# Second block of a fused four-layer kernel: channel-major gating, a gate behind the rows, and a centring matrix

## What was changed

Four things change in the arithmetic of the second block. The gates are made channels x tokens, with the bias inside the sigmoid; the input gate meets k*v after the turn, and the output gate meets the rows after the turn, where the second norm's weight and bias ride on ScalarE's copy out of PSUM. The memory is turned back by a product with a matrix that takes off each group's mean. q is not divided by its length; instead the second norm's epsilon is multiplied by the length squared (as k's, floored). The shared expert uses SiLU instead of a tanh with a halved weight. The tables of turns and banks are new for the whole kernel.

```diff
 DUE: every list of turns is replaced; two of them
-    "proj": "469 459 470 471 485 490 488 486 498 501 497 503 525 524 523 521",
+    "proj": "471 466 469 470 491 490 488 492 495 500 497 499 524 522 523 521",
-    "scaled": "356 378 358 381 412 429 408 427 430 447 433 448 476 505 478 503",
+    "scaled": "354 372 355 370 386 408 389 407 412 427 411 428 453 475 448 473",
...
     def rows(k, b):
...
+            pe.wait_ge(*s.last("scaled", [(b, half, 1) for half in PAIRS]))
...
     def out(k, b, i):
...
+            pe.wait_ge(*(at("gate_rows", b) if k == 1 else at("rowed", k, b)))
...
-    def gate(b, tt):
-        to = bank("gate", b, tt)
+    def gate(b, n):
+        to = bank("gate", b, n)
...
-        products(to[:, :], [(m.conv[b % 2][:, kc, tt * P:(tt + 1) * P], m.wgates[:, kc, :]) for kc in range(KC)]).then_inc(*s.done("gate"))
+        products(to[:, :], [(m.wgates[:, kc, n * P:(n + 1) * P], m.conv[b % 2][:, kc, :]) for kc in range(KC)]).then_inc(*s.done("gate"))
...
     def mem_turn(b, half):
...
-                made = turn(to[:, n * C + kc * P:n * C + (kc + 1) * P], m.memT[b % 2][:, kc, tt * P:(tt + 1) * P], m.ident)
+                made = mm(to[:, n * C + kc * P:n * C + (kc + 1) * P], m.memT[b % 2][:, kc, tt * P:(tt + 1) * P], m.centre[:, :], start=True, stop=True)
...
     def half(k):
-        dve.wait_ge(*s.loaded("rest1" if k == 1 else "shared3"))
+        dve.wait_ge(*s.loaded("shared3"))
...
-    def gate_out(b, tt):
-        to = bank("gate", b, tt)
-        dve.wait_ge(*at("gate", b, tt))
-        dve.wait_ge(*s.loaded("vec1"))
-        fresh1(b)
-        if b >= 2:
-            dve.wait_ge(*s.last("finish", [(b - 2, half_, 1) for half_ in PAIRS]))
-        V.tensor_tensor(m.gates[b % 2][:, tt, :], to[:, :], m.gate_bias[:, :], ALU.add).then_inc(*s.done("gate_out"))
...
     def norm_sum(b):
...
-        V.tensor_reduce(norms[:, :, :, :].rearrange("p s t h -> p t s h"), m.qk_sq[b % 2][:, :, :].rearrange("p t (s h d) -> p t s h d", s=2, d=D), AX.X, ALU.add).then_inc(*s.done("norm_sum"))
+        V.tensor_reduce(norms[:, :, :, :].rearrange("p s t h -> p t s h"), m.qk_sq[b % 2][:, :, :].rearrange("p t (s h d) -> p t s h d", s=2, d=D), AX.X, ALU.add).then_inc(*dve.up())
+        dve.wait_ge(*dve.own())
+        V.tensor_scalar(norms[:, 0, :, :], norms[:, 0, :, :], 1e-24, EPS, ALU.max, ALU.mult).then_inc(*s.done("norm_sum"))
...
     def norm_inv(b):
-        norms = m.norms[b % 2]
+        keys_ = m.norms[b % 2][:, 1, :, :]
...
-        V.tensor_scalar(norms[:, :, :, :], norms[:, :, :, :], 1e-12, None, ALU.max).then_inc(*dve.up())
-        dve.wait_ge(*dve.own())
-        V.reciprocal(norms[:, :, :, :], norms[:, :, :, :]).then_inc(*s.done("norm_inv"))
+        V.tensor_scalar(keys_, keys_, 1e-12, None, ALU.max).then_inc(*dve.up())
+        dve.wait_ge(*dve.own())
+        V.reciprocal(keys_, keys_).then_inc(*s.done("norm_inv"))
...
     def flow(b):
-        to = m.inflow[b % 2]
+        grouped = m.inflow[b % 2][:, :, :].rearrange("p t (h d) -> p (t h) d", d=D)
...
+        dve.wait_ge(*at("norm_inv", b))
+        V.tensor_tensor(grouped, grouped, m.norms[b % 2][:, 1, :, :].rearrange("p t h -> p (t h)").unsqueeze(2).to_broadcast([P, TT * H, D]), ALU.mult).then_inc(*s.done("flow"))
...
+    def admitted(b):
+        to, gate_ = bank("inflow_turn", b), m.gates[b % 2][:, 0:KC, :]
+        dve.wait_ge(*at("inflow_turn", b))
...
-        V.tensor_tensor(to[:, :, :], to[:, :, :], m.gates[b % 2][:, :, 0:C], ALU.mult).then_inc(*dve.up())
-        dve.wait_ge(*at("norm_inv", b))
-        dve.wait_ge(*dve.own())
-        grouped = to[:, :, :].rearrange("p t (h d) -> p (t h) d", d=D)
-        V.tensor_tensor(grouped, grouped, m.norms[b % 2][:, 1, :, :].rearrange("p t h -> p (t h)").unsqueeze(2).to_broadcast([P, TT * H, D]), ALU.mult).then_inc(*s.done("flow"))
...
-    def q_norm(b):
-        dve.wait_ge(*at("norm_inv", b))
-        q = m.qkv[b % 2][:, :, 0:C].rearrange("p t (h d) -> p t h d", d=D)
-        V.tensor_tensor(q, q, m.norms[b % 2][:, 0, :, :].unsqueeze(3).to_broadcast([P, TT, H, D]), ALU.mult).then_inc(*s.done("q_norm"))
+        V.tensor_tensor(gate_, to[:, :, :], gate_, ALU.mult).then_inc(*s.done("admitted"))
...
     def scan(b, kc):
-        to = bank("inflow_turn", b)
-        dve.wait_ge(*at("inflow_turn", b))
+        dve.wait_ge(*at("admitted", b))
...
-        V.tensor_tensor_scan(m.memT[b % 2][:, kc, :], m.gamma[b % 2][:, kc, :], to[:, kc, :], 0.0, ALU.mult, ALU.add).then_inc(*s.done("scan"))
+        V.tensor_tensor_scan(m.memT[b % 2][:, kc, :], m.gamma[b % 2][:, kc, :], m.gates[b % 2][:, kc, :], 0.0, ALU.mult, ALU.add).then_inc(*s.done("scan"))
...
-    def centre(b, half_, last):
+    def centre(b, half_):
...
-        if last:
-            dve.wait_ge(*at("finish", b, half_, 0))
-            dve.wait_ge(*at("q_norm", b))
-            V.tensor_tensor(m.inflow[b % 2][:, part, :], m.normed[b % 2][:, part, :], m.qkv[b % 2][:, part, 0:C], ALU.mult).then_inc(*dve.up())
-            dve.wait_ge(*dve.own())
-        else:
-            dve.wait_ge(*at("mem_out", b, half_))
-            if b >= 2:
-                dve.wait_ge(*at("rows", 1, b - 2))
+        dve.wait_ge(*at("finish", b, half_))
+        V.tensor_tensor(m.inflow[b % 2][:, part, :], m.normed[b % 2][:, part, :], m.qkv[b % 2][:, part, 0:C], ALU.mult).then_inc(*dve.up())
+        dve.wait_ge(*dve.own())
...
     def spread(b, half_, last):
...
-        V.tensor_scalar(small("var"), small("var"), 1.0 / D, EPS, ALU.mult, ALU.add).then_inc(*s.done("spread"))
+        if last:
+            floor = m.norms[b % 2][:, 0, 2 * half_:2 * half_ + 2, :].rearrange("p t h -> p (t h)")
+            V.scalar_tensor_tensor(small("var"), small("var"), 1.0 / D, floor, ALU.mult, ALU.add).then_inc(*s.done("spread"))
+        else:
+            V.tensor_scalar(small("var"), small("var"), 1.0 / D, EPS, ALU.mult, ALU.add).then_inc(*s.done("spread"))
...
-    def finish(b, half_, last):
+    def finish(b, half_):
...
-        bias = (m.gn_b if last else m.mn_b)[:, :].unsqueeze(1).to_broadcast([P, 2, C])
...
-        dve.wait_ge(*at("weighted", b, half_, last))
-        V.tensor_tensor(normed, normed, bias, ALU.add).then_inc(*(dve.up() if last else s.done("finish")))
-        if last:
-            dve.wait_ge(*at("gate_sig", b, half_))
-            dve.wait_ge(*dve.own())
-            V.tensor_tensor(normed, normed, m.gates[b % 2][:, part, C:2 * C], ALU.mult).then_inc(*s.done("finish"))
+        dve.wait_ge(*at("weighted", b, half_))
+        V.tensor_tensor(normed, normed, m.mn_b[:, :].unsqueeze(1).to_broadcast([P, 2, C]), ALU.add).then_inc(*s.done("finish"))
...
+    def gate_rows(b):
+        rows_ = m.rowsT[1][:, :, :]
+        dve.wait_ge(*at("rowed", 1, b))
+        dve.wait_ge(*at("gate_sig", b, 2))
+        dve.wait_ge(*at("gate_sig", b, 3))
+        V.tensor_tensor(rows_, rows_, m.gates[b % 2][:, KC:2 * KC, :], ALU.mult).then_inc(*s.done("gate_rows"))
...
     def shared_out(k, b, c):
         if k == 1:
-            V.scalar_tensor_tensor(h, h, 1.0, to[0:n_rows, 0, :], ALU.add, ALU.mult).then_inc(*dve.up())
-            dve.wait_ge(*dve.own())
...
     def rowed(k, b):
...
+        if k == 1:
...
+            for kc in range(KC):
+                A.activation(m.rowsT[1][:, kc, :], to[:, kc, :], ACT.Identity, bias=m.gn_b[:, kc:kc + 1], scale=m.gn_w[:, kc:kc + 1]).then_inc(*(s.done("rowed") if kc else act.up()))
+            return
...
-    def gate_sig(b, half_):
-        g = m.gates[b % 2][:, 2 * half_:2 * half_ + 2, :]
...
-        A.activation(g, g, ACT.Sigmoid).then_inc(*s.done("gate_sig"))
+    def gate_sig(b, n):
+        to = bank("gate", b, n)
...
+        fresh1(b)
+        if b >= 2:
+            act.wait_ge(*(s.last("scan", [(b - 2, kc) for kc in range(KC)]) if n < KC else at("gate_rows", b - 2)))
+        A.activation(m.gates[b % 2][:, n, :], to[:, :], ACT.Sigmoid, bias=m.gate_bias[:, n:n + 1]).then_inc(*s.done("gate_sig"))
...
     def norm_root(b):
-        norms = m.norms[b % 2][:, :, :, :]
+        norms = m.norms[b % 2][:, 1, :, :]
...
     def mem_out(b, half_):
...
-        A.copy(m.inflow[b % 2][:, 2 * half_:2 * half_ + 2, :], to[:, :].rearrange("p (t c) -> p t c", t=2)).then_inc(*s.done("mem_out"))
+        if b >= 2:
...
+        A.copy(m.normed[b % 2][:, 2 * half_:2 * half_ + 2, :], to[:, :].rearrange("p (t c) -> p t c", t=2)).then_inc(*s.done("mem_out"))
...
     def shared_tanh(k, b, c):
...
-        A.activation(m.shared_h[k][0:n_rows, c, :], to[0:n_rows, 0, :], ACT.Tanh, scale=0.5).then_inc(*s.done("shared_tanh"))
+        h = m.shared_h[k][0:n_rows, c, :]
+        if k == 1:
+            A.activation(h, to[0:n_rows, 0, :], ACT.Silu).then_inc(*s.done("shared_tanh"))
+        else:
+            A.activation(h, to[0:n_rows, 0, :], ACT.Tanh, scale=0.5).then_inc(*s.done("shared_tanh"))
...
-    def weighted(b, half_, last):
-        pool.wait_ge(*at("scaled", b, half_, last))
+    def weighted(b, half_):
```

(172 more changed lines are left out.)

## The program it belongs to

```python
x_conv = silu(causal_depthwise_conv(x, conv_w) + conv_b)
q = l2norm((x @ Wq.T).reshape(B, T, 16, 16))      # t / max(|t|, 1e-12)
k = l2norm((x @ Wk.T).reshape(B, T, 16, 16))
v = (x @ Wv.T).reshape(B, T, 16, 16)
input_gate = sigmoid(x_conv @ Wig.T + b_ig)
gamma = sigmoid(x_conv @ Wg.T + b_g)              # one per head
mem[t] = gamma[t] * mem[t-1] + input_gate[t] * k[t] * v[t]
mem_n = group_norm(mem, mn_w, mn_b, 16 groups, eps 1e-5)
out = group_norm(mem_n * q, gn_w, gn_b, 16 groups, eps 1e-5)
out = out * sigmoid(x_conv @ Wog.T + b_og) @ Wo.T
# beside it: x + top-2 of 16 experts(x) + (silu(x Ws1) * (x Ws3)) Ws2
```

## Baseline

| | |
|---|---|
| time, median of 3 | 1364.27 us |
| the profiled execution | 1363.54 us, span 1362.2 us |
| PE busy (matmul) | 1214.3 us, 89% of the span |
| DVE busy | 975.4 us, 72% |
| ACT busy | 658.8 us, 48% |
| POOL busy | 423.3 us, 31% |
| mean granted TensorE clock | 0.945 of full speed |

### Its profile

How to read it: one execution, slowest core, us unless ns; L and a number is a source line. 1 busy time by engine, 2 the same in 40 slices (tenths; PEclk the granted TensorE clock), 3 DMA queues, 4 the chain that set the end, 5 groups by cost and what they waited for, 6 DMA issues and landing times.

```text
span 1362.2 us, 19768 instructions
## 1 busy us (share of the span) xinstructions
PE 1214.3 (89%) x7753; PEld 796.7 (58%) x7772; DVE 975.4 (72%) x1840; ACT 658.8 (48%) x961; POOL 423.3 (31%) x402
## 2 busy tenths in 40 slices
PE   1789999999999776699689999999899899989998
PEld 0568777677655333355337888888446445545544
DVE  8977466776758998986378663548976878767671
ACT  4345565765665464445113241321484385276373
POOL 5455540034003140531444330235213323321320
PEclk9879999999999788899858999999799899999999
DMA  6200000002140000016412300001500100100110
GB/s 179 97 1 1 1 1 2 2 1 72 45 131 32 0 32 0 32 62 217 151 50 42 34 22 1 0 1 24 120 1 1 47 1 2 47 0 1 49 45 16
DMA packets 31436, 53.24 MB, mean 39 GB/s; under 512 B 4880, under 2 KB 19440, under 8 KB 30576
## 3 DMA queue, kind: packets, MB, share of 16 engines
q1 hardware_dynamic: 27264, 41.02, 9.5%
q0 software_dynamic: 4080, 10.97, 3.6%
HBM read 44.03 MB, written 10.52 MB: 40 GB/s over the span
## 4 chain that ended last, share of the span: by engine, by line
PE 61%; DVE 21%; issue 7%; ACT 6%; POOL 3%; DMA 2%; DVEq 0%; POOLq 0%; ACTq 0%
PE pair L646 20%; PE bank L646 16%; PE bank L734 6%; PE pair L702 5%; PE pair L722 4%; DVE max L1142 3%; PE pair L684 3%; ACT probs L1649 2%; PE pair L692 1%; PE pair L713 1%; DMA gathered<-outbox,slots 1%; POOL gathered L2004 1%; DVE xn L1061 1%; PE bank L742 1%; PE pair L915 1%
## 5 line engine op out<-in xcount | busy, mean ns | idle before, releaser
L1142 DVE TENSOR_REDUCE max<-pair 128x2 f32<-128x1024 f32 (+3 forms) x256 | 254.5, 1020 | 95.9 <-PE pair L692 51.5
L1649 ACT ACTIVATE probs<-pair 128x1024 f32<-128x1024 f32 (+3 forms) x256 | 212.7, 867 | 93.0 <-PE pair L692 53.6
L702 PE MATMUL pair<-ks,qs 50*128 50x512 f32 (+3 forms) x512 | 113.6, 460 | 17.9 <-DVE max L1142 5.9
L1962 POOL TENSOR_TENSOR h_low<-hidden,h_high 128x512 fp32r<-128x512 f32 x64 | 83.1, 1303 | 147.1 <-ACT h_high L1684 146.9
L734 PE MATMUL bank<-probs,v 128*32 128x512 f32 (+3 forms) x1024 | 114.0, 524 | 1.6 <-ACT probs L1649 1.4
L722 PE MATMUL pair<-qs,ks 52*128 52x512 f32 (+3 forms) x512 | 106.5, 435 | 5.9 <-ACT qs L1637 2.2
L2022 POOL TENSOR_TENSOR h<-mix_h,h 128x512 bf16<-128x512 f32 x48 | 55.7, 1172 | 133.2 <-DVE mix_h L1546 71.2
L702 PEld LDWEIGHTS pair<-ks,qs 50*128 50x128 f32 x512 | 49.7, 194 | 74.7 <-DVE max L1142 28.3
L722 PEld LDWEIGHTS pair<-qs,ks 52*128 52x128 f32 x512 | 47.4, 185 | 75.2 <-issue 19.6
L1676 ACT ACTIVATE hidden<-pair 128x512 f32<-128x512 f32 x64 | 37.6, 597 | 93.7 <-PE pair L646 78.0
L1192 DVE SCALAR_TENSOR_TENSOR hidden<-hidden,pair 128x512 f32<-128x512 f32 x64 | 43.6, 681 | 44.0 <-ACT hidden L1676 43.8
(11 more groups left out here) (334 smaller groups left out, 2993.6 us busy)
## 6 DMA issues: line engine op xcount, KB each, us to landing
expert_in<-in_experts_in SPq DMA_DIRECT2D x16, 352.0 KB, 4.7
expert_out<-in_experts_out SPq DMA_DIRECT2D x16, 256.0 KB, 5.7
h<-comb SPq DMA_DIRECT2D x4, 1024.0 KB, 5.1
tern_raw<-in_ffn_in SPq DMA_DIRECT2D x8, 256.0 KB, 3.6
x<-in_x SPq DMA_DIRECT2D x4, 512.0 KB, 5.7
inbox<-zeros SPq DMA_DIRECT2D x4, 512.0 KB, 6.3
tokens<-inbox SPq DMA_DIRECT2D x16, 128.0 KB, 3.1
outbox<-expert_y SPq DMA_DIRECT2D x16, 128.0 KB, 3.1
```

Source lines behind the costliest of these rows:

```text
L702: made = mm(to[:, hh, 0:n], m.qs[g % 2][r0:r0 + AUG + 2, p, qt * P:(qt + 1) * P], m.ks[g % 2][r0:r0 + AUG + 2, p, 0:n], start=True, stop=k ...
L1142: V.tensor_reduce(m.max[:, g % 2, qt, 2 * p:2 * p + 2], to[:, :, 0:n], AX.X, ALU.max).then_inc(*s.done("top"))
L1649: A.activation(m.probs[(2 * kt + p) % 4][:, :, q0:T], to[:, :, q0:T], ACT.Exp, scale=0.25).then_inc(*s.done("exp"))
L1962: Q.tensor_tensor(m.h_low[k][:, j, :], m.hidden[k][j % 2][:, :], m.h_high[k][:, j, :].bitcast(F32), ALU.subtract).then_inc(*s.done("low"))
```

## Measured

Run time went down by 1.5%.

The kernel after takes 1343.65 us (median of 4 runs, 1339.80 to 1345.55) for 1364.30 us before: a ratio of 0.9846 with a 95% interval of 0.9829 to 0.9864. That is 20.7 us less, outside the noise and in the range that was given. The profiled execution of the kernel after is the shortest of its runs: 1339.8 us, span 1338.5 us.

A forecast was written before the change was run, and what follows sets the result against it. VectorE was taken to bound the second block's recurrence, with TensorE next. Some 40 us net off VectorE, two thirds counted, gave 27 us less than before: 1337 us, range 1322 to 1352.

The forecast's parts named there:

- VectorE sets the pace in the recurrence: Second block's recurrence, 440 to 600 us: VectorE busy 148.6 of 160 us, TensorE 120.2, so less VectorE work shortens it.
- The change takes a net 40 us off VectorE: Second block: 45.0 us of VectorE work removed, 4.9 added for the turned rows, leaving VectorE about 108 us.
- TensorE is the next bound: Second block's recurrence: TensorE's 120 us allow at most 40 us gain, less because part of its work waits for the chain.
- two thirds of 40 us: Share of the recurrence's possible gain counted as reaching the kernel time: 27 us.
- The new tables move the other stages little: Outside the second block: the new tables were expected to change the other stages little; no size was given.
- the way to the other side: Other stages, bound by TensorE: new order costs 2.5% of 1200 us, 30 us, kernel ends at 1367; slower given 0.04.
- The product that centres adds a few us to TensorE: Second block: the matrix product that centres was expected to add a few us to TensorE.
- ScalarE takes bias and weight in passes that it made anyway: Second block: ScalarE takes bias and weight in existing passes, with 78 us free there.

## Looking back

### Why the prediction came out as it did

The forecast was 1337 us, 27 us less, with a range of 1322 to 1352; measured were 1343.65 us, 20.7 less. The main cause of the gain is VectorE's lighter load in the second block's recurrence, in an order that was laid out for it: between the first gate product and the first expert product VectorE's busy time went from 182.5 to 145.1 us and the stretch from 201.5 to 163.2. When 56 multiplications whose result nobody reads were put back on VectorE, its busy time in that stretch rose by 26.5 us, the stretch by 25.6 us, and the kernel took 1366.7 us, 23 more. So two thirds of the stretch's gain went when some 70% of what VectorE had been relieved of came back.

- *VectorE sets the pace in the recurrence.* Right: with the work put back each us of VectorE's busy time cost the stretch 0.97 us, or 0.78 us for each us of instructions added, since instructions overlap.
- *The change takes a net 40 us off VectorE.* Nearly: over the whole kernel its busy time fell by 36.8 us (975.4 to 938.6), 3 us less than that.
- *TensorE is the next bound, so that two thirds of 40 us, 27 us, come.* The share of two thirds was mis-sized: the stretch gave 38.3 us, nearly the whole of the 40 named as the limit. One reason is that TensorE's busy time, taken as fixed, held time at half clock, granted when TensorE idled behind VectorE (it was 0.50 from 528 to 536 us, in and behind a wait of 6.9 us for a step of VectorE). Over the whole stretch the clock was 0.90 before, about 40 us at half speed, and 0.98 after, about 7 us, and TensorE's busy time fell from 158.0 to 148.1 us, so that it still had 15 us free in a stretch of 163.2 instead of 5. With VectorE's work put back the clock fell to 0.94. No run changed the clock alone, so how many of the missed 11 us are the clock's is not shown. The Trainium skill, in "TensorE: Matmul & The Clock Gate", Part 1, says that the clock is a gate with a full and a half rate that is opened by TensorE's own activity. The trace agrees in this stretch: the clock fell in the long waits, and TensorE was busy for 78% of the time at 0.90 and for 91% at 0.98.
- *The new tables move the other stages little.* Wrong, and it is the step that failed. Outside the recurrence the profiled execution got 14.6 us longer. The kernel after with the tables of before behind the last expert product took 1328.0 us, 15.7 us less than with its own, and the kernel before with the new tables there took 1376.5 us, 11.2 us more. With the old tables behind the experts the change is therefore worth 37 us, not 20.7.
- *An order that costs more elsewhere was named as the way to the other side.* It was given 30 us, enough to undo the whole gain. It is real, and was 11 to 16 us.
- *The product that centres adds a few us to TensorE.* Right: 8.3 us for the 5.6 of the turn that it replaces.
- *ScalarE takes bias and weight in passes that it made anyway.* Not quite: its busy time in the stretch rose from 102.8 to 111.0 us, 5.1 of these 8.2 for 34 table loads (which make a set of functions ready) in place of 30, and TensorE now waits 4.9 us there for the sigmoids. Each load took 1283 ns. The Trainium skill gives the same figure for every set of functions, in "ScalarE: Activation LUTs", section "What ACT_TABLE_LOAD costs", and the trace agrees.

So the mechanism in the recurrence was right, but the total came near by luck, because two errors cancelled: 11 us too little for the recurrence, and 11 to 16 us behind it that were not counted. The forecast also said nothing on a condition that the runs point to, that the gain needs an order made for the new steps. With the new arithmetic in the order of before, and the new steps put where their inputs are ready, the kernel took 1375.5 us: VectorE had its 145 us of work, and idled 68 us in a stretch of 213.5. With the same arithmetic and the same tables behind the experts, but the new order up to them, it took 1328.0 us. Part of these 47 us is the way in which the steps were put in: the same rule applied to the kernel after cost 11.8 us (1355.5 us, 38 table loads in the stretch for 34), and in the old order it made 45. How much of the rest is the old order's is open. The old arithmetic in the new order, its steps put in by the same kind of rule, took 1432.0 us, with 229.0 us in the stretch: no gain there either.

Left open: what the last 2 to 7 us of the recurrence's 38.3 are, whether VectorE's work acts there as load or as part of each sequence's chain, how the old order would do with the new steps well placed, and which of the new tables' choices behind the experts cost 5 us of the fourth block at the same clock.

### What to carry to other kernels

When the busiest engine of a stretch is relieved, do not take the next engine's busy time as the floor before looking at its granted clock: part of that busy time may be half clock earned by waiting, and goes away with the wait. In a kernel with fixed lists per engine, lighter work can bring nothing when the new steps stand in the wrong places. And an order made anew for the whole kernel has to be judged stretch by stretch: keep the old tables where the arithmetic has not changed, here worth another 16 us. When a sum of instruction times is set against a change of busy time, check that both count overlapping instructions the same way: here the one price per us is 0.78 and the other 0.97.

### What was not expected of the hardware

- Steps moved by a few places on two engines cost much: with 38 places of ScalarE's list and 10 of VectorE's changed, and the same work but for 4 more table loads (5.1 us of ScalarE), the recurrence went from 163.2 to 174.9 us and the clock in it from 0.98 to 0.95.
- A fourth block that TensorE keeps busy for 92% of the time (281.4 of 306.4 us, 291.2 of 317.7) still had clocks of 0.96 and 0.92: the mean busy share of a stretch did not tell its clock.
- Runs of one kernel spread more here than the 0.04% of the first three of before: the kernel with VectorE's work put back ranged from 1362.1 to 1372.6 us in 10 runs, and before from 1360.7 to 1366.9 in 13. In the 10 runs the time follows the mean granted clock, from 0.955 in the shortest to 0.941 in the longest.
